# Folding the layer norm's weight and bias into the projections of a two-layer conditioned attention kernel

## The chip, the cores and the metric

The kernel runs on one core of one Trainium2 chip. A core has five engines with a queue of instructions each: TensorE (PE in the profile; its weight loads are listed as PEld), VectorE (DVE), ScalarE (ACT), GpSimd (POOL) and SyncE (SP, which only issues transfers here). The engines run side by side and wait for each other through semaphores. The metric is the time of one execution on the device in microseconds (us); the median of three runs of the kernel before is 432.56 us (431.56 to 432.63).

## The reference

Two blocks run one after the other on x of 4 batches x 512 tokens x 256 features, in float32. Both begin with a layer norm whose weight and bias are arrays of 256 values, and project its result to q, k and v:

```python
xn = _ln(x, ln_w, ln_b)                          # (x - mean) * rsqrt(var + EPS) * w + b
q = xn @ Wq + bq
k = xn @ Wk + bk + (1.0 - src_mask) * -1000000.0
q = softmax(q.reshape(b, t, h, dh), axis=-1)
k = softmax(k.reshape(b, t, h, dh), axis=1)
v = ((xn @ Wv + bv) * src_mask).reshape(b, t, h, dh)
att = einsum('bnhd,bnhl->bhdl', k, v)
y = einsum('bnhd,bhdl->bnhl', q, att).reshape(b, t, d)
scale, shift = split(silu(emb) @ W_emb + b_emb)
hh = _ln(y, ln2_w, ln2_b) * (1.0 + scale) + shift
x = x + silu(hh) @ W_out + b_out
```

This is layer 0 (8 heads of 32, linear attention). Layer 1 has 16 heads of 16 and a full softmax over the 512 keys of a token; its norm, its three projections and everything behind the attention have the same form.

## The kernel before, in words

Tokens lie on the 128 partitions for the norms, features for the products that follow. A batch is 4 tiles of 128 tokens x 256 features; the 256 features make 2 blocks (`f`) of 128.

*Layer 0.* `stage_a(0)` takes batch 0 up to q, k and v: DVE makes the statistics (L773, L780), GpSimd the reciprocal root (`norm`, L466 and L468), DVE the normalised tiles without weight and bias (`norm_apply`, L796), PE turns them (`a_turn`, L1120) into PSUM, and ACT brings each block of 128 features to SBUF as `xn_t` (`take_xn_t`, L542), an Identity activation whose scale is `ln_w` and whose bias is `ln_b`, one value per partition. PE then makes the keys (`a_keys`, L1143) and q with v (`a_qv`, L1149). DVE adds the biases: `bias_col` for the keys together with the mask (L837), `bias_qv0` for q and v (L846). `both(b)` runs the second half of batch b (L1182 is its first step on PE) together with the first half of batch b+1.

*Layer 1* runs in turns of 16 steps. A turn's `side` and `read_side` functions put the norm, the projections and the `xn_t` evictions of the next batch between the attention's score products, exponentials (L652) and row maxima (L961) of the current one.

*The setup* lies in and behind `stage_a(0)`. SyncE issues all loads in one order. `condition` on DVE makes the conditioning vector's SiLU (L748 to L751); `rest_of_setup` on PE multiplies it with both embedding weights (L1098), lets ACT copy the partial sums (L612) and adds them up with a product (L1107); `rest_of_setup` on DVE adds `b_emb` (L757), which releases PE for `both(0)`, and derives the modulation from it. On GpSimd, `plus_bias` (L474) adds the output bias to x, and `clear` then fills the tails of two attention stacks and `v1` (the memsets of L448 and L450) and splits the mask into parts (L455 to L460).

`keep_warm` (L1085) is products of zeros whose result nobody reads.

The orders of the engines' instructions are written out by hand in these functions; nothing reorders them later.

Of the kernel before, what the change touches and what calls it, by code (L numbers as in the profile page):

```python
# [10 lines left out]
P = 128  # L11
# [49 lines left out]
def build(nc, a, out):  # L61
    with ExitStack() as ctx:
# [26 lines left out]
        bias_col = cols[:, 24:30].rearrange("p (i f) -> p i f", f=KT)  # L89
        cond = cols[:, 30:46].rearrange("p (c b) -> p c b", b=B)  # L90
        vec = sb("vec", [P, 5 * D])
        bias_qv0 = vec[:, 0:2 * D]
        bias_v1 = vec[:, 2 * D:3 * D]
        bias_out = vec[:, 3 * D:5 * D].rearrange("p (i d) -> p i d", i=2)
        cond_tanh = sb("cond_tanh", [P, TE // P, B])
# [33 lines left out]
        cond_part = tanh_h  # L129
# [42 lines left out]
        loads = ("cols", "ident", "x_first", "w_k0", "w_qv0", "vectors", "masks", "w_qkv1", "w_emb", "w_out", "x_rest")  # L172
        loaded = {name: sem(f"loaded_{name}") for name in loads}
        s_tanh_c, s_cond_t, s_ident_bf = sem("s_tanh_c"), sem("s_cond_t"), sem("s_ident_bf")
        s_emb_ps, s_setup = sem("s_emb_ps"), sem("s_setup")
        s_setup_pool, s_setup_dve = sem("s_setup_pool"), sem("s_setup_dve")
        s_zeros = sem("s_zeros")
        s_emb_read = sem("s_emb_read")
# [142 lines left out]
        def _(sp):  # L321
# [212 lines left out]
        def _(act):  # L534
# [71 lines left out]
            def stage_a(b):  # L606
# [128 lines left out]
        def _(dve):  # L735
# [9 lines left out]
            def condition():  # L745

                dve.wait_ge(s_tanh_c, 1)
# [4 lines left out]

# [736 lines left out]
```

## Time and profile before

| | |
|---|---|
| median of three runs | 432.56 us (431.56 to 432.63) |
| the profiled execution's own time | 431.56 us |
| its span, first to last instruction | 429.8 us |
| busy share of PE, DVE, ACT, POOL | 91%, 75%, 57%, 21% |
| mean granted clock of TensorE | 0.988 |
| `stage_a(0)` and the setup, up to the first L1182 | 29.03 us of the span |

The span is what the trace covers; the rest of the execution's time lies around it. A busy share is a mean over the whole run, whose stages have different limits, so it does not say by itself which engine a stage waits for: that is read from the chain of waits and the timeline of the stage. A granted clock of 1.00 is TensorE's level of 2.4 GHz, 0.50 is 1.2 GHz.

### The profile page before, as it was taken

What the parts mean: (1) busy time and instruction counts of PE and PEld (TensorE: products, weight loads), DVE (VectorE), ACT (ScalarE), POOL (GpSimd) and SP (SyncE); (2) the same over time, 40 slices, a digit from 0 to 9 for tenths busy, and PEclk for the clock granted to TensorE, in tenths of its full rate; (3) what the DMA queues carried; (4) which work ended last, traced back from release to release, by engine and by line L of the source; (5) the groups of instructions that cost most, each with busy time, mean ns of one, the idle gap of its engine ahead of it and who ended that gap; (6) DMA issues with size and microseconds to landing.
All of it is one profiled execution on the core that took longest, in us unless ns stands there. A gap on an engine that the chain in (4) does not pass through costs nothing.

```text
span 429.8 us, 6491 instructions
## 1 busy us (share of the span) xinstructions
PE 393.2 (91%) x1943; PEld 179.0 (42%) x1943; DVE 323.1 (75%) x694; ACT 245.3 (57%) x431; POOL 89.9 (21%) x82
## 2 busy tenths in 40 slices
PE   6998989899958999999989999988999998899996
PEld 2455564744725223334323435523334532233324
DVE  3798989796377996767888977789878786978123
ACT  2251635416422157876667886577796667667742
POOL 1964031230351010252011142101134100100010
PEclk9899999999989999999999999999999999989999
DMA  8930100000564020256220245620036522000101
GB/s 235 372 102 6 24 0 24 2 1 0 172 188 152 7 74 1 76 172 201 75 75 2 76 137 167 191 77 0 0 123 195 187 62 76 1 2 1 51 0 49
DMA packets 25768, 36.08 MB, mean 84 GB/s; under 512 B 2120, under 2 KB 21000, under 8 KB 25744
## 3 DMA queue, kind: packets, MB, share of 16 engines
q1 hardware_dynamic: 25744, 35.79, 26.4%
q8 instruction: 12, 0.20, 0.2%
q14 instruction: 12, 0.10, 0.1%
HBM read 20.96 MB, written 14.69 MB: 83 GB/s over the span
## 4 chain that ended last, share of the span: by engine, by line
PE 62%; DVE 21%; ACT 6%; issue 6%; POOL 3%; DMA 1%; DVEq 0%; ACTq 0%; SPq 0%; POOLq 0%
PE ps L1326 13%; PE ps L1149 11%; PE ps L1310 10%; PE ps L1281 10%; DVE row_max L961 8%; PE ps L1135 5%; PE ps L1120 3%; PE ps L1143 3%; DVE stats L773 2%; PE ps L1195 2%; ACT probs L652 2%; PE ps L1340 2%; DVE xn_in L796 2%; DVE xn_mid L796 1%; POOL rstd L468 1%
## 5 line engine op out<-in xcount | busy, mean ns | idle before, releaser
L961 DVE TENSOR_REDUCE row_max<-ps 128x1 f32<-128x512 f32 x256 | 167.5, 685 | 45.1 <-PE ps L1281 44.2
L652 ACT ACTIVATE probs<-ps 128x512 f32<-128x512 f32 x256 | 142.1, 594 | 63.1 <-PE ps L1310 62.3
L1281 PE MATMUL ps<-k_stack,q_stack 99*128 99x512 bf16 x256 | 98.3, 384 | 7.7 <-DVE row_max L961 5.8
L1310 PE MATMUL ps<-q_stack,k_stack 101*128 101x512 bf16 x256 | 96.5, 383 | 5.0 <-ACT probs L652 5.0
L1326 PE MATMUL ps<-probs,v 128*32 128x512 f32 x512 | 70.9, 612 | 0.0
L1310 PEld LDWEIGHTS ps<-q_stack,k_stack 101*128 101x128 bf16 x256 | 24.6, 98 | 67.0 <-ACT probs L652 34.5
L1281 PEld LDWEIGHTS ps<-k_stack,q_stack 99*128 99x128 bf16 x256 | 25.0, 98 | 55.6 <-DVE row_max L961 38.0
L466 POOL TENSOR_TENSOR var_eps<-mean_var,eps_col 128x4 f32<-128x4 f32 x15 | 3.0, 199 | 175.6 <-DVE mean_var L780 175.6
L1149 PE MATMUL ps<-w_out,tanh_h 128*128 128x256 f32 x128 | 30.6, 380 | 0.2
L480 POOL TENSOR_TENSOR qk_rest<-qk,qk_part 128x1024 f32<-128x1024 f32 x8 | 17.1, 2136 | 57.2 <-ACT qk_part L567 57.2
L1149 PE MATMUL ps<-w_qv,xn_t 128*128 128x512 f32 x64 | 28.8, 592 | 0.0
L1085 PE MATMUL ps<-zeros 128*128 128x512 bf16 x87 | 27.1, 407 | 1.2 <-DVE zeros L743 1.2
L1149 PEld LDWEIGHTS ps<-w_out,tanh_h 128*128 128x128 f32 x128 | 24.1, 190 | 6.7 <-DVE tanh_h L806 1.8
L483 POOL TENSOR_TENSOR qk_part<-qk_rest,qk_part 128x1024 bf16<-128x1024 f32 x8 | 17.0, 2130 | 41.4 <-ACT qk_part L571 41.4
L542 ACT ACTIVATE xn_t<-ps,cols 128x512 f32<-128x512 f32 x16 | 11.9, 770 | 20.1 <-PE ps L1120 19.5
L1326 PEld LDWEIGHTS ps<-probs,v 128*32 128x32 f32 x512 | 11.2, 108 | 22.9 <-issue 19.2
L578 ACT ACTIVATE probs<-probs,k_negmax 128x512 f32<-128x512 f32 x8 | 5.8, 722 | 26.0 <-DVE k_negmax L839 26.0
L559 ACT ACTIVATE qk<-ps,cols 128x512 f32<-128x512 f32 x16 | 11.0, 687 | 16.8 <-PE ps L1135 16.8
L474 POOL TENSOR_TENSOR x<-x,vec 128x1024 f32<-128x1024 f32 (+1 forms) x8 | 18.9, 2361 | 0.0
L660 ACT COPY max_row<-ps 8x512 bf16<-8x512 bf16 x16 | 8.9, 558 | 16.0 <-PE ps L1294 16.0
L1149 PEld LDWEIGHTS ps<-w_qv,xn_t 128*128 128x128 f32 x64 | 11.9, 190 | 13.9 <-issue 13.9
L1149 PE MATMUL ps<-w_v,xn_t 128*128 128x256 f32 x64 | 16.9, 387 | 0.8 <-ACT qk L559 0.8
(113 smaller groups left out, 500.6 us busy)
## 6 DMA issues: line engine op xcount, KB each, us to landing
scratch<-qk_part SPq DMA_DIRECT2D x16, 384.0 KB, 2.9
q_stack<-scratch SPq DMA_DIRECT2D x16, 384.0 KB
k_stack<-scratch SPq DMA_DIRECT2D x16, 384.0 KB
scratch<-qk_part SPq DMA_DIRECT2D x16, 256.0 KB, 2.5
scratch<-qk_part SPq DMA_DIRECT2D x16, 128.0 KB, 1.8
x<-in_x SPq DMA_DIRECT2D x1, 1536.0 KB, 13.3
out<-x SPq DMA_DIRECT2D x3, 512.0 KB, 3.6
mask_wide<-in_mask_BxSx_fk SPq DMA_DIRECT2D x4, 256.0 KB, 3.3
```

What stands on the lines that cost most here:

```text
L474: nc.gpsimd.tensor_tensor(tokens_of(b), tokens_of(b), bias_out[:, layer:layer + 1, :].to_broadcast([P, NT, D]), ALU.add).then_inc(plus_rea ...
L480: nc.gpsimd.tensor_tensor(qk_rest[:, f, :, :], qk[:, f, :, :], qk_part[:, 0, f, :, :], ALU.subtract).then_inc(rest_ready.sem, 1)
L483: nc.gpsimd.tensor_tensor(qk_part[:, 2, f, :, :], qk_rest[:, f, :, :], qk_part[:, 1, f, :, :], ALU.subtract).then_inc(part2_ready.sem, 1)
L652: nc.scalar.activation(probs[:, s % PROBS, hh, :], ps[:, SCORES + u % 3, :], ACT.Exp).then_inc(probs_ready.sem, 1)
L796: nc.vector.tensor_scalar(xn[m][:, n, :], src[:, n, :], mean_var[m][:, n, 0:1], rstd[m][:, n:n + 1], ALU.subtract, ALU.mult).then_inc(xn_r ...
L961: nc.vector.tensor_reduce(row_max[:, g, n, m:m + 1], ps[:, MAXIMA + i % 2, :], AX.X, ALU.max).then_inc(a_read.sem, 1)
L1085: mm(ps[:, bank, :], zeros[:, 0:P], zeros[:, :], start=True, stop=True)
L1135: last = mm(ps[:, bank, :], wt[:, half, o * P:(o + 1) * P], xn_t[1][:, half, :], start=(half == 0), stop=(half == KT - 1))
L1149: last = mm(out_cols, left[:, f, n * P:(n + 1) * P], wt[:, f, 0:width], start=(f == 0), stop=(f == KT - 1))
L1281: mm(ps[:, MAXIMA + i % 2, :], q_stack[0:K_MAX, h, n * P:(n + 1) * P], k_stack[0:K_MAX, h, :], start=True, stop=True).then_inc(a_ps.sem, 1)
L1310: mm(ps[:, SCORES + u % 3, :], k_stack[0:K_EXP, g * HG + hh, m * P:(m + 1) * P], q_stack[0:K_EXP, g * HG + hh, :], start=True, stop=True). ...
L1326: last = mm(ps[32 * hh:32 * hh + 32, OUTPUT, :], v1[:, m, g * HG + hh, :], probs[:, s % PROBS, hh, :], start=(m == 0), stop=(m == NT - 1))
```

## The change

Since (n * w + b) @ W = n @ (diag(w) W) + b @ W, the norm's weight can be multiplied into the rows of W, and its bias turned into a constant that is added to the projection's bias. The change does this once, on the chip, for the six projections of both layers, and reduces all 16 `xn_t` evictions to plain copies.

- Loads: `consts` (which holds the identity that PE's transposes need) moves behind the three weights of layer 0, which share one semaphore now, and gets two more columns, `sum_sides`.
- DVE, `weights0`: copies `ln_b` into a wide form, 128 columns per value, then does what `condition` did; all of it ahead of the first statistics.
- PE, before the first transposes: `bias_column` (4 products with one column) and `bias_row` (2 products of 512 columns) multiply `ln_b` with layer 0's weights.
- DVE, `biases0`, behind the first `norm_apply`: `gains` multiplies the weights of layer 0 by `ln_w` in place (4 instructions), then two adds make `bias_col` and `bias_qv0`. PE's keys wait for the last of the four (`s_weights0`).
- PE, `rest_of_setup`: `bias_row` for layer 1's v, 4 products for its q and k, and 2 that turn the latter into columns; ACT copies once more in between.
- DVE, `rest_of_setup`: two adds ahead of `emb`, and six instructions of `gains` behind it.

```diff
             load("x_first", x[:, 0, :, :], ...)
+            load("w_k0_qv0", w_k0[:, :, :], rows(a["L0_cond_Wk"]))
+            load("w_k0_qv0", w_qv0[:, :, 0:D], rows(a["L0_cond_Wq"]))
+            load("w_k0_qv0", w_qv0[:, :, D:2 * D], rows(a["L0_cond_Wv"]))
             load("ident", consts[:, :], a["consts"])
-            load("w_k0", w_k0[:, :, :], rows(a["L0_cond_Wk"]))
-            load("w_qv0", w_qv0[:, :, 0:D], rows(a["L0_cond_Wq"]))
-            load("w_qv0", w_qv0[:, :, D:2 * D], rows(a["L0_cond_Wv"]))
...
-                nc.scalar.activation(xn_t[layer][:, f, :], ps[:, bank, :], ACT.Identity, bias=ln_b[:, layer, f:f + 1],
-                                     scale=ln_w[:, layer, f:f + 1]).then_inc(xnt_ready[layer].sem, 1)
+                nc.scalar.copy(xn_t[layer][:, f, :], ps[:, bank, :]).then_inc(xnt_ready[layer].sem, 1)
...
+                act.wait_ge(s_part_ps, 3)
+                nc.scalar.copy(bias_part, ps[:, 5, 0:D]).then_inc(s_part, 1)
...
+            def gains(layer, weights):
+                for f in range(KT):
+                    for wt in weights:
+                        last = nc.vector.tensor_scalar(wt[:, f, :], wt[:, f, :], ln_w[:, layer, f:f + 1], None, ALU.mult)
+                return last
+            def biases0():
+                dve.wait_ge(s_bias0_ps, 1)
+                gains(0, (w_k0, w_qv0)).then_inc(s_weights0, 1)
+                nc.vector.tensor_tensor(bias_col[:, 0, :], ps[:, 4, 0:KT], bias_col_in[:, 0, :], ALU.add)
+                dve.wait_ge(loaded["vectors"], 16)
+                link(nc.vector.tensor_tensor(bias_qv0[:, :], ps[:, 5, :], bias_qv0_in, ALU.add))
...
             def rest_of_setup():
...
-                dve.wait_ge(s_emb_ps, 1)
+                dve.wait_ge(s_bias1_ps, 1)
+                nc.vector.tensor_tensor(bias_col[:, 1:3, :], ps[:, 4, 32:32 + 2 * KT]..., bias_col_in[:, 1:3, :], ALU.add)
+                nc.vector.tensor_tensor(bias_v1[:, :], ps[:, 5, D:2 * D], bias_v1_in, ALU.add)
                 nc.vector.tensor_tensor(emb[:, :, :, :], ps[:, 4, 0:2 * 4 * B]..., ALU.add
-                                        ).then_inc(s_emb_read, 1)
+                                        ).then_inc(s_bias1_read, 1)
+                link(gains(1, (w_q1, w_k1, w_v1)))
...
             def stage_a(b):
+                weights0()
                 st = StageA(b)
                 dve.wait_ge(loaded["x_first"], 16)
                 st.stats()
-                condition()
                 norm_apply(0, b, tokens_of(b))
+                biases0()
                 st.mask()
...
+            def bias_column(to, wt, layer):
+                for o in range(KT):
+                    for f in range(KT):
+                        last = mm(to[:, o:o + 1], wt[:, f, o * P:(o + 1) * P], ln_b[:, layer, f:f + 1], start=(f == 0), stop=(f == KT - 1))
+                return last
+            def bias_row(to, wt, layer):
+                for f in range(KT):
+                    last = mm(to, ln_b_wide[:, layer, f, :], wt[:, f, :], start=(f == 0), stop=(f == KT - 1))
+                return last
...
+                bias_row(ps[:, 5, D:2 * D], w_v1, 1)
+                for side, wt in enumerate((w_q1, w_k1)):
+                    for f in range(KT):
+                        c = KT * side + f
+                        last = mm(ps[32 * c:32 * c + 32, 5, 0:D], ln_b_wide[:, 1, f, 0:32], wt[:, f, :], start=True, stop=True)
+                last.then_inc(s_part_ps, 1)
...
+                pe.wait_ge(s_part, 3)
+                for o in range(KT):
+                    last = mm(ps[:, 4, 32 + o:32 + 2 * KT:KT], bias_part[:, o * P:(o + 1) * P], sum_sides, start=True, stop=True)
+                last.then_inc(s_bias1_ps, 1)
...
+            pe.wait_ge(loaded["w_k0_qv0"], 3 * 16)
+            bias_column(ps[:, 4, 0:KT], w_k0, 0)
+            bias_row(ps[:, 5, :], w_qv0, 0).then_inc(s_bias0_ps, 1)
             pe.wait_ge(loaded["ident"], 16)
...
-                pe.wait_ge(loaded["w_k0"], 16)
+                pe.wait_ge(s_weights0, 1)
                 a_keys(b)
-                pe.wait_ge(loaded["w_qv0"], 2 * 16)
                 a_qv(b, range(NT))
```

Line numbers in the changed kernel are higher: the turning products L1120 are L1176 there, the keys L1143 are L1199, the first step of `both` L1182 is L1238, `gains` is L766.

PE at the start of the program, before (`zeros` is `keep_warm`; `consts,xn_in` are the transposes of the normalised tiles, `xn_t,w_k` the keys):

```order
L1085 MATMUL ps<-zeros 128x512 x15
L1120 MATMUL ps<-consts,xn_in 128x128 [waits xn_ready0,loaded_ident]
L1120 MATMUL ps<-consts,xn_in 128x128 [waits xn_ready0] x3
L1120 MATMUL ps<-consts,xn_in 128x128 x4
L1085 MATMUL ps<-zeros 128x512 x4
L1143 MATMUL ps<-xn_t,w_k 128x512 [waits xnt_ready0,loaded_w_k0]
```

The same place on PE in the changed kernel:

```order
L1114 MATMUL ps<-zeros 128x512 x15
L1122 MATMUL ps<-cols,w_k 128x1 [waits loaded_w_k0_qv0,s_wide,loaded_cols]
L1122 MATMUL ps<-cols,w_k 128x1 x3
L1128 MATMUL ps<-w_qv,ln_b_wide 128x512 x2
L1176 MATMUL ps<-consts,xn_in 128x128 [waits xn_ready0,loaded_ident]
L1176 MATMUL ps<-consts,xn_in 128x128 [waits xn_ready0] x3
L1176 MATMUL ps<-consts,xn_in 128x128 x4
L1114 MATMUL ps<-zeros 128x512 x4
L1199 MATMUL ps<-xn_t,w_k 128x512 [waits xnt_ready0,s_weights0]
```

Six products stand ahead of the transposes now, and the keys wait for `s_weights0` in place of a load.

DVE in `stage_a(0)`, before (`mean_var` are the statistics, `mask_wide` the key mask, `probs` holds the keys there):

```order
L780 BN_AGGR mean_var<-stats 128x2 x4
L748 MEMSET cond_t 128x128 [waits s_tanh_c]
L750 SCALAR_TENSOR_TENSOR cond_t<-cond_tanh,cols 128x4x4 [waits s_setup_dve]
L751 TENSOR_SCALAR cond_t<-cond_t 128x4x4 [waits s_setup_dve]
L796 TENSOR_SCALAR xn_in<-x,mean_var,rstd 128x256 [waits rstd_ready0,stats_ready0]
L796 TENSOR_SCALAR xn_in<-x,mean_var,rstd 128x256 x3
L832 TENSOR_SCALAR mask_wide<-mask_wide 128x512 [waits mask0_loaded]
L837 SCALAR_TENSOR_TENSOR probs<-ps,cols,mask_wide 128x512 [waits k0_ps,loaded_vectors,dve_a]
```

The same stretch in the changed kernel:

```order
L809 BN_AGGR mean_var<-stats 128x2 x4
L825 TENSOR_SCALAR xn_in<-x,mean_var,rstd 128x256 [waits rstd_ready0,stats_ready0]
L825 TENSOR_SCALAR xn_in<-x,mean_var,rstd 128x256 x3
L766 TENSOR_SCALAR w_k<-w_k,cols 128x256 [waits s_bias0_ps]
L766 TENSOR_SCALAR w_qv<-w_qv,cols 128x512
L766 TENSOR_SCALAR w_k<-w_k,cols 128x256
L766 TENSOR_SCALAR w_qv<-w_qv,cols 128x512
L773 TENSOR_TENSOR bias_col<-ps,cols 128x2
L775 TENSOR_TENSOR bias_qv<-ps,vec 128x512 [waits loaded_vectors]
L861 TENSOR_SCALAR mask_wide<-mask_wide 128x512 [waits mask0_loaded,s_setup_dve]
```

The conditioning has moved ahead of the statistics, and the four scalings with two adds stand between the normalised tiles and the mask. GpSimd's list is the same in both kernels: `plus_bias`, the memsets, the parts of the mask.

## Rows read from the trace of the kernel before

**Rows 1.** The page's shares of the chain that ended last, by engine.
```profile
PE 62%; DVE 21%; ACT 6%; issue 6%; POOL 3%; DMA 1%; DVEq 0%; ACTq 0%; SPq 0%; POOLq 0%
```

**Rows 2.** The chain in order of time: start us, us, what.
```profile
11.78 4.78 PE ps L1143 x8
...
29.03 1.10 PE ps L1182 x8
...
33.98 0.41 DVE xn_in L796
...
49.97 3.72 PE ps L1149 x16
```

**Rows 3.** Windows: us, then busy us of PE, PEld, DVE, ACT, POOL; PEclk, DMA share, GB/s.
```profile
10.86:14.13 3.27, 3.27 (x6) 1.18 (x5) 1.87 (x1) 0.64 (x1) 3.21 (x2) 0.50 1.06 407
11.65:28.40 16.75, 16.70 (x63) 7.80 (x62) 14.39 (x18) 5.28 (x12) 16.09 (x10) 0.93 0.79 269
```

**Rows 4.** Timeline, 0 to 24 us: start, us, engine, line; SP and POOL.
```profile
1.65 0.51 SPq L323 DMA_DIRECT2D consts<-in_consts  x1
...
3.19 0.47 SPq L323 DMA_DIRECT2D w_qv<-in_L_cond_Wv  x1
...
10.45 2.35 POOL L474 TENSOR_TENSOR x<-x,vec 128x1024 f32<-128x1024 f32 x1
...
12.86 3.67 POOL L448 MEMSET q_stack<- 32x4096 f32 x1
...
16.59 3.51 POOL L448 MEMSET k_stack<- 32x4096 f32 x1
...
20.15 1.81 POOL L450 MEMSET v<- 128x2048 f32 x1
```

**Rows 5.** The same timeline, DVE.
```profile
8.25 1.38 DVE L796 TENSOR_SCALAR xn_in<-x,mean_var,rstd 128x256 f32<-128x256 f32 x4 [0.99 <-POOL rstd L468]
...
11.21 1.87 DVE L832 TENSOR_SCALAR mask_wide<-mask_wide 128x512 f32<-128x512 f32 x1 [1.58 <-DMA mask_wide<-in_mask_BxSx_fk]
...
18.05 2.07 DVE L819 COPY mask_now<-by_batch 128x4 f32<-128x4 f32 x1
```

**Rows 6.** Timelines of DVE and POOL near 122 us, instruction by instruction.
```profile
122.27 2.50 DVE L796 TENSOR_SCALAR xn_mid<-y,mean_var,rstd 128x256 f32<-128x256 f32 x1 [1.47 <-POOL rstd L468]
122.28 2.34 POOL L474 TENSOR_TENSOR x<-x,vec 128x1024 f32<-128x1024 f32 x1
124.58 2.17 POOL L480 TENSOR_TENSOR qk_rest<-qk,qk_part 128x1024 f32<-128x1024 f32 x1
124.69 2.21 DVE L796 TENSOR_SCALAR xn_mid<-y,mean_var,rstd 128x256 f32<-128x256 f32 x1
```

**Rows 7.** Groups by line and form: busy us, mean ns of one, idle before.
```profile
L981 DVE TENSOR_TENSOR y<-ps,o_rec 128x256 f32<-128x256 f32 x16 | 6.8, 425 | 0.5
...
L542 ACT ACTIVATE xn_t<-ps,cols 128x512 f32<-128x512 f32 x16 | 11.9, 770 | 20.1 <-PE ps L1120 19.5 <-PE ps L1128 0.5
...
L681 ACT COPY o_sb<-ps 128x512 f32<-128x512 f32 x16 | 9.4, 584 | 6.8 <-PE ps L1326 6.8
```

**Rows 8.** What PE waited for: us in total, times, longest.
```profile
PE ps L1135 <- ACT xn_t L542: 0.7, 1, 0.7
```

**Rows 9.** The view of transfers: issue, count, KB, us from issue to landing.
```profile
w_qv<-in_L_cond_Wv SPq DMA_DIRECT2D x1, 256.0 KB, 5.5
...
consts<-in_consts SPq DMA_DIRECT2D x1, 130.0 KB, 3.5
```

**Rows 10.** Timeline, 16 to 29 us, PE.
```profile
16.38 7.03 PE L1149 MATMUL ps<-w_qv,xn_t 128*128 128x512 f32 x16
...
23.34 1.06 PE L1098 MATMUL ps<-qk,cond_t 128*32 128x512 f32 x8
...
26.51 1.84 PE L1107 MATMUL ps<-consts,tanh_h 128*128 128x4 f32 x16
```

**Rows 11.** Timeline, 24 to 52 us, POOL.
```profile
32.13 1.03 POOL L468 TENSOR_TENSOR rstd<-var_eps,minus_half 128x4 f32<-128x4 f32 x1
```

More of the change, by code:

```diff
@@ L70, in counted @@
             return Signal(sem(name), per_batch)
-        consts = sb("consts", [P, 2 * P + B])
+        consts = sb("consts", [P, 2 * P + B + 2])
         ident = consts[:, 0:P]
@@ L76, in build @@
         sum_batches = consts[:, 2 * P:2 * P + B]
+        sum_sides = consts[:, 2 * P + B:2 * P + B + 2]
         ident_bf = sb("ident_bf", [P, P], BF16)
@@ L128, in build @@
             qk_part[:, 0:2, :, :, :].rearrange("p a f s t -> p (a f s t)").bitcast(F32))]
-        cond_part = tanh_h
+        cond_part, bias_part = tanh_h, half_h[:, 0, 0:D]
         mask1_wide = qk_rest[0:B, :, :, :].rearrange("p f s t -> p (f s) t")
@@ L169, in build @@
         SIDE = 7
-        loads = ("cols", "ident", "x_first", "w_k0", "w_qv0", "vectors", "masks", "w_qkv1", "w_emb", "w_out", "x_rest")
+        loads = ("cols", "ident", "x_first", "w_k0_qv0", "vectors", "masks", "w_qkv1", "w_emb", "w_out", "x_rest")
         loaded = {name: sem(f"loaded_{name}") for name in loads}
-        s_tanh_c, s_cond_t, s_ident_bf = sem("s_tanh_c"), sem("s_cond_t"), sem("s_ident_bf")
-        s_emb_ps, s_setup = sem("s_emb_ps"), sem("s_setup")
+        s_tanh_c, s_cond_t, s_wide, s_ident_bf = sem("s_tanh_c"), sem("s_cond_t"), sem("s_wide"), sem("s_ident_bf")
+        s_bias0_ps, s_weights0, s_bias1_ps, s_setup = sem("s_bias0_ps"), sem("s_weights0"), sem("s_bias1_ps"), sem("s_setup")
         s_setup_pool, s_setup_dve = sem("s_setup_pool"), sem("s_setup_dve")
         s_zeros = sem("s_zeros")
-        s_emb_read = sem("s_emb_read")
+        s_bias1_read = sem("s_bias1_read")
         s_last = sem("s_last")
@@ L743, in _, with weights0 @@
             nc.vector.memset(zeros[:, :], 0.0).then_inc(s_zeros, 1)
-            def condition():
+            def weights0():
+                dve.wait_ge(loaded["cols"], 16)
+                nc.vector.tensor_copy(ln_b_wide[:, :, :, :], ln_b[:, :, :].unsqueeze(3).to_broadcast([P, 2, KT, P])
+                                      ).then_inc(s_wide, 1)
                 dve.wait_ge(s_tanh_c, 1)
@@ L845, in take_qv @@
                     dve.wait_ge(qv_ps.sem, qv_ps.at(self.b, n + 1))
-                    nc.vector.tensor_tensor(qv[:, n, :], ps[:, n, :], bias_qv0, ALU.add).then_inc(qv_read.sem, 1)
+                    nc.vector.tensor_tensor(qv[:, n, :], ps[:, n, :], bias_qv0[:, :], ALU.add).then_inc(qv_read.sem, 1)
                 def centre(self, j):
@@ L988, in take_v @@
                 nc.vector.tensor_tensor(v_sum[:, 2 * j:2 * j + 2, :], ps[:, SIDE, :].rearrange("p (n d) -> p n d", d=D),
-                                        bias_v1.unsqueeze(1).to_broadcast([P, 2, D]), ALU.add
+                                        bias_v1[:, :].unsqueeze(1).to_broadcast([P, 2, D]), ALU.add
                                         ).then_inc(v_sum_ready.sem, 1)
@@ L1088, in _ @@
             keep_warm(WARM_START, 7)
+            def bias_column(to, wt, layer):
+                for o in range(KT):
+                    for f in range(KT):
+                        last = mm(to[:, o:o + 1], wt[:, f, o * P:(o + 1) * P], ln_b[:, layer, f:f + 1],
+                                  start=(f == 0), stop=(f == KT - 1))
+                return last
[3 more added lines that the diff above has]
+                return last
             def rest_of_setup():
@@ L1106, in rest_of_setup @@
                         q = (i * 4 + o) * B
-                        last = mm(ps[:, 4, q:q + B], cond_part[:, i, o * P:(o + 1) * P], sum_batches, start=True, stop=True)
-                last.then_inc(s_emb_ps, 1)
-                pe.wait_ge(loaded["w_qkv1"], 3 * 16)
-                pe.wait_ge(loaded["w_out"], 2 * 16)
-                pe.wait_ge(s_emb_read, 1)
+                        mm(ps[:, 4, q:q + B], cond_part[:, i, o * P:(o + 1) * P], sum_batches, start=True, stop=True)
+                pe.wait_ge(s_part, 3)
+                for o in range(KT):
+                    last = mm(ps[:, 4, 32 + o:32 + 2 * KT:KT], bias_part[:, o * P:(o + 1) * P], sum_sides, start=True, stop=True)
+                last.then_inc(s_bias1_ps, 1)
+                pe.wait_ge(loaded["w_out"], 2 * 16)
+                pe.wait_ge(s_bias1_read, 1)
+            pe.wait_ge(loaded["cols"], 16)
+            pe.wait_ge(s_wide, 1)
+            pe.wait_ge(loaded["w_k0_qv0"], 3 * 16)
+            bias_column(ps[:, 4, 0:KT], w_k0, 0)
+            bias_row(ps[:, 5, :], w_qv0, 0).then_inc(s_bias0_ps, 1)
             pe.wait_ge(loaded["ident"], 16)
@@ L1481 @@
     arrays["consts"] = np.concatenate([
-        row[:, None] == row, row[:, None] // DH0 == row // DH0, row[:, None] % 32 == np.arange(B)], axis=1).astype(np.float32)
+        row[:, None] == row, row[:, None] // DH0 == row // DH0, row[:, None] % 32 == np.arange(B),
+        (row[:, None] % 32 == 0) & (row[:, None] // 32 // KT == np.arange(2))], axis=1).astype(np.float32)
     aps = {name: nc.dram_tensor(f"in_{name}", v.shape, mybir.dt.from_np(v.dtype), kind="ExternalInput").ap()
```

16 lines of the change are left out of this document (11 added, 5 removed).

## The prediction, made before the changed kernel ran

> **What bounds the kernel now.** Read the page's shares of the chain first: PE holds 62% of it, DVE 21%, ACT only 6% [rows 1]. ACT is the engine that the change relieves, so its gain is small by that row alone. Next read the chain in order of time [rows 2] over the first 34 us, where the change adds its work: the keys' products (L1143) enter it at 11.78 us (the first begins at 11.65 in the timeline), the first turn of batch 0's second half (L1182) begins at 29.03, and the next batch's normalised tiles at 33.98. The chain takes DVE for most of the time between, but a window from 11.65 to 28.40 shows PE without a gap [rows 3]: the two engines are equally late. So whatever delays the keys, or lengthens PE's list behind them, moves everything after it.
>
> Last read what GpSimd does there and which DVE instructions it holds up [rows 4 to 6]. That decides this case.
>
> **The change, part by part.** The sum is made against the profiled run, 431.56 us, the lowest of the three; their median is 1.00 above it.
>
> *Evictions.* The 16 instructions `xn_t` lose two per-partition operands. L542 takes 0.770 us; a plain copy of the same shape, L681, takes 0.584 [rows 7]. That is 0.19 us each, 3.0 us of ACT in all: the upper bound if every one were on the path, 0 the lower. PE's matmuls waited for an `xn_t` once in the whole run, 0.7 us [rows 8]; a shorter eviction can take 0.19 of that, and what it frees on ACT is time that ACT mostly has. I take 0.4 us gained, nearer to that row.
>
> *Bias products of layer 0.* They stand on PE ahead of the first transposes and wait for the last of three weight loads. Wv was issued at 3.19 [rows 4] and took 5.5 us, so it landed at 8.69 [rows 9]; the 130 KB of `consts` now come behind it. `consts` was issued at 1.65 and took 3.5 us, so it landed at 5.15; the three weights behind it, 768 KB, took 3.54 us from there, so 130 KB are some 0.6 us and Wv lands near 8.1. Then 4 products with one column, in 8 instructions, priced like L1107's, 1.84/16 = 0.115 us each, 0.92 us; then 2 products of 512 columns, in 4 instructions at 7.03/16 = 0.44 us, 1.76 us [rows 10]; with 0.2 us until DVE sees it, they end near 11.0. With Wv at 7.6 to 8.7, and at half the clock for the last piece, 10.4 to 12.0.
>
> *Scaling the layer-0 weights.* Four TENSOR_SCALAR (256, 512, 256, 512 columns, SBUF to SBUF) on DVE wait for that end, since they overwrite what the products read, and the keys now wait for all four. Alone they are cheap: L796 of 256 columns runs at 1.38/4 = 0.345 us [rows 5]. But they meet GpSimd's `plus_bias` L474 (10.45 to 12.80) and the three big memsets behind it, 3.67, 3.51 and 1.81 us [rows 4]. In that stretch the two DVE instructions of one SBUF input waited for exactly these: L832 began at 11.21 and finished at 13.08, 0.28 us behind L474's end, and the copy of four columns, L819, took 2.07 us and ended at 20.12 with the memset of `k_stack` (20.10) [rows 5]. And they take turns: at 122.27 one L796 waited 2.50 us for L474; the next one, queued directly behind it, lost the place to GpSimd's L480 and waited another 2.21 us [rows 6]. Each finished about 0.15 us after GpSimd did. So each of the four pays one GpSimd instruction: 12.80 + 0.15; memset 3.50, + 0.28 = 16.73; memset 3.50, + 0.15 = 20.38; memset 1.81, + 0.28 = 22.47. (3.50 for both big memsets: the first one's 3.67 holds its own wait for L832.) With 0.13 us to PE the keys start at 22.6 instead of 11.65: **10.95 us**. Nothing hides it: PE has only the transposes and four warming products in between, ACT and POOL wait for nobody there.
>
> That a memset holds DVE up rests on L819 alone. The Trainium skill, "SBUF — State Buffer", Who interferes with whom, says that a DVE copy or `tensor_scalar` in its two-port mode and any GpSimd instruction exclude each other for a whole instruction. By that rule the sum stands; were only reading instructions in the way, the time would be that of the second rival.
>
> *Clock.* Before, PE's granted clock was 0.50, the 1.2 GHz level, from 10.86 to 14.13, while PE had been idle or thinly used before it [rows 3]; the keys lost half of 2.48 us by it. Now PE stands idle for some 9 us ahead of the keys, so the keys start at the low level; if it lasts 3.3 us as before, 0.4 us more is lost. Bounds 0 and 2.
>
> *Setup of layer 1 on PE*, behind the last qv product and on the chain: the row for `w_v` is 4 instructions of 256 columns at 3.72/16 = 0.23 us [rows 2], 0.93; the 8 of 32 output rows cost up to 1.06 us, as L1098 with twice the columns [rows 10], 0.5 at least; I take 1.04. The 4 that turn the bias cost 0.46. Together **2.4 us**. ACT's additional copy (0.4 us) runs beside the warming products. On DVE, ahead of the release of PE, come two adds, 0.19 and 0.43 us (L981's price, [rows 7]): **0.6 us**.
>
> *Scaling the layer-1 weights.* 6 x 0.33 = 1.95 us on DVE, behind the add that releases PE and ahead of the next batch's statistics, with GpSimd through by then. The statistics' reader on GpSimd, L468, ended at 33.16 [rows 11], and the tiles that use it began at 33.98 [rows 2], with 0.1 us of handover: 0.72 us of room. **1.2 us** remain.
>
> *Free edits.* The wide copy of `ln_b` and the conditioning now run before x arrives at 4.8, while DVE idles. `ident` comes later, but PE is at the bias products until then.
>
> Sum: 10.95 + 0.4 + 2.4 + 0.6 + 1.2 - 0.4 = 15.15, so 446.7 beside the profiled run and, with the 1.0 by which the median lies above it, **447.7 us**.
>
> **The rivals.**
>
> *One or two gains slip ahead of `plus_bias`.* If Wv lands below 7.5, the bias ends before 10.45, and the first gain is past before L474: the last one then follows the memset of `k_stack`, at 20.4, 445.6 us; two ahead, at 16.9, 442. Against it: 11.0 is the better estimate of the end.
>
> *The four run in one go* once it is DVE's turn, at 12.80, or the memsets do not bar them. Then 2 x 0.33 + 2 x 0.46 = 1.6 us, keys at 14.5, 2.9 us late instead of 10.95, and no clock term: 446.7 - 8.05 - 0.4 = 438.3, with the median's 1.0 **439.3**. Against it stands the second wait of [rows 6]; for it, that there GpSimd's next instruction waited for nothing, while each memset waits 0.06 us for the one before it. The Trainium skill, "VectorE: DVE Perf Modes", Two Vector instructions with no wait between them, lets such a pair start overlapped unless the second is held, which would favour this rival. The trace has that overlap (the second L796 starts 0.08 us before the first ends), and the second still waited.
>
> *Faster.* The bias products fill PE's idle stretch, the clock stays up (1.24 us back), every eviction counts (3.0), and the additions cost their least (0.93 + 0.5 + 0.46 on PE, 0.5 + 0.5 on DVE, 2.9 together). That is -1.3 us, 430.3 beside the profiled run and 431.3 as a median, if the scaling is done by 11.65, the point from which it decides. It would need the weights some 1 us earlier than [rows 9] gives and nothing of GpSimd between: against it speak [rows 9] and [rows 4 to 6].
>
> *No difference:* the same with half of the evictions on the path, 432 to 434.
>
> **How the numbers follow.** Measurements of this kernel tell 0.3%, 1.3 us, from no change. Chances: the forecast 0.62, 445.5 to 451 (the clock's bound above it, and a bias end past 12.80, which shifts each wait by one memset and ends the last at 22.5 to 24.7); gains slipping ahead 0.12, 441 to 445.5; in one go 0.16, 437 to 441; no difference 0.05; faster 0.05. The range from 438.5 to 451.0 leaves out the last two and the low edge of the third. Slower 0.90, same 0.05, faster 0.05.
>
> **What would show it.** In the new trace: the bias products ending at 10.4 to 12.0; four L766 rows of about 2, 3.5, 3.5 and 2 us, each ending just behind a GpSimd instruction; first key product at 20 to 25 with a low granted clock; L1238 some 14 us later than L1182 was; from there on the same distances as before. It is wrong if the four rows are short, if GpSimd is held up by them instead, or if the stretch from the keys to L1238 shrinks because DVE meets no more of GpSimd's work in it.

## The result and the profile after

The changed kernel takes **445.51 us** (442.48 to 446.91, 4 runs) beside 432.58 us of the kernel before (431.56 to 432.63, 4 runs). The ratio, which takes in all 23 runs of the changed kernel, is 1.0317, 95% interval 1.0272 to 1.0362; the two medians alone give 1.0299. The forecast was 447.7 us, from 438.5 to 451.0. The profiled run of the changed kernel took 446.91 us with a span of 445.0; it is the slowest of its four, and the profiled run of before (431.56) was the fastest of its own. So the two profiled runs differ by 15.35 us, the medians by 12.9. The steps below are read from the traces.

First the page's shares of the chain, which answer to [rows 1], then the chain in order of time over the first 49 us, which answers to [rows 2] (start us, us, what):

```profile
PE 62%; DVE 20%; issue 7%; ACT 6%; POOL 3%; DMA 1%; SPq 0%; DVEq 0%; ACTq 0%; POOLq 0%
```

```profile
2.71 4.79 DMA w_qv<-in_L_cond_Wv
...
8.66 1.84 PE ps L1128 x4
...
10.52 1.82 DVE w_k L766
12.35 3.66 issue
16.00 3.68 DVE w_k L766
19.68 2.03 DVE w_qv L766
...
21.75 6.12 PE ps L1199 x8
...
42.88 1.20 PE ps L1238 x8
...
48.93 0.42 DVE xn_in L825
```

The shares hide the change, since 15 us are 3% of the span. The chain shows it: the third weight lands at 7.50, the bias products end at 10.50, and from there to 21.71 the chain is DVE at the layer-0 weights (3.66 us of the second one it calls "issue"). The keys (L1199) start at 21.75 and not at 11.65 [rows 3]. The second half's first turn (L1238, L1182 before) starts at 42.88 and not at 29.03, the next batch's normalised tiles at 48.93 and not at 33.98 [rows 2].

What holds DVE stands in the timeline of DVE and GpSimd over the same stretch, as in [rows 4, 5] (start us, us, engine, line):

```profile
9.83 2.36 POOL L479 TENSOR_TENSOR x<-x,vec 128x1024 f32<-128x1024 f32 x1
...
10.52 1.82 DVE L766 TENSOR_SCALAR w_k<-w_k,cols 128x256 f32<-128x256 f32 x1 [0.98 <-PE ps L1128]
...
12.25 3.54 POOL L453 MEMSET q_stack<- 32x4096 f32 x1
12.27 3.81 DVE L766 TENSOR_SCALAR w_qv<-w_qv,cols 128x512 f32<-128x512 f32 x1
...
15.85 3.67 POOL L453 MEMSET k_stack<- 32x4096 f32 x1
16.00 3.68 DVE L766 TENSOR_SCALAR w_k<-w_k,cols 128x256 f32<-128x256 f32 x1
...
19.59 1.84 POOL L455 MEMSET v<- 128x2048 f32 x1
19.60 2.10 DVE L766 TENSOR_SCALAR w_qv<-w_qv,cols 128x512 f32<-128x512 f32 x1
...
21.93 1.92 POOL L460 TENSOR_SCALAR qk_rest<-qk_rest 4x512 f32<-4x512 f32 x1
...
22.40 0.43 DVE L861 TENSOR_SCALAR mask_wide<-mask_wide 128x512 f32<-128x512 f32 x1
```

Each of the four scalings ends just behind one GpSimd instruction: 12.34 behind 12.19, 16.08 behind 15.79, 19.68 behind 19.52, 21.70 behind 21.43. The four take 11.2 us; alone, as a later run shows, they take 1.4. GpSimd is hardly held up: its four instructions follow each other with gaps of 0.06 to 0.07 us, and the memset of `k_stack` takes 3.67 us in place of 3.51 [rows 4]. Not every GpSimd instruction holds DVE up: the mask, right behind, takes 0.43 us while GpSimd's L460 runs (the last two rows).

Behind the keys the distances are nearly those of before. The rows of PE's timeline, for [rows 10], and the windows (us, then busy us of PE, PEld, DVE, ACT, POOL; PEclk, DMA share, GB/s), for [rows 3]:

```profile
21.75 6.12 PE L1199 MATMUL ps<-xn_t,w_k 128*128 128x512 f32 x8 [9.54 <-DVE w_qv L766]
27.71 7.03 PE L1205 MATMUL ps<-w_qv,xn_t 128*128 128x512 f32 x16
...
39.46 1.84 PE L1155 MATMUL ps<-consts,tanh_h 128*128 128x4 f32 x16
```

```profile
16.00:18.00 2.00, 0.00 (x0) 0.00 (x0) 2.00 (x2) 0.00 (x0) 2.00 (x1) 0.60 1.10 355
...
21.75:27.87 6.12, 6.12 (x9) 2.73 (x10) 2.47 (x5) 0.71 (x2) 5.67 (x7) 0.60 0.30 105
...
46.00:47.00 1.00, 1.00 (x7) 1.00 (x6) 0.96 (x9) 0.84 (x1) 0.04 (x1) 0.50 0.00 0
```

With PE idle, its granted clock falls to the 1.2 GHz level (0.50 from 18 us on) while it waits, and the keys run mostly at it: 5.96 us from the first key product to the first of L1205, against 4.73 before (16.38 [rows 10] less 11.65). A second stretch at 0.50 lies near 44 to 47 us, where before the clock was full. From 48.93 to about 113 us the two traces keep the same distance, 14.95 us.

The relief that the change was to bring is there, and small. The group of the evictions, and the one row where PE waited for them, for [rows 7, 8]:

```profile
L547 ACT COPY xn_t<-ps 128x512 f32<-128x512 f32 x16 | 8.9, 581 | 21.1 <-PE ps L1176 20.6 <-PE ps L1184 0.5
```

```profile
PE ps L1191 <- ACT xn_t L547: 0.5, 1, 0.5
```

One eviction takes 581 ns in place of 770, 3.0 us less in all; PE's one wait for it is 0.5 us in place of 0.7. ACT waits 21.1 us ahead of these copies and waited 20.1 ahead of the evictions before [rows 7], so it had time to spare there already.

### The profile page after: what moved, and what is told of

Same layout as the page of the kernel before. It is cut to its first block, busy times and chain, and to the rows that moved or that the text cites. A ratio compares the mean times of both kernels' runs of the same rounds, so it can differ in the third digit from the quotient of the medians.

```text
span 445.0 us, 6566 instructions
## 1 busy us (share of the span) xinstructions
PE 401.5 (90%) x1971; PEld 184.4 (41%) x1971; DVE 330.9 (74%) x709; ACT 243.0 (55%) x432; POOL 89.8 (20%) x82
## 4 chain that ended last, share of the span: by engine, by line
PE 62%; DVE 20%; issue 7%; ACT 6%; POOL 3%; DMA 1%; SPq 0%; DVEq 0%; ACTq 0%; POOLq 0%
PE ps L1381 12%; PE ps L1205 12%; PE ps L1365 9%; PE ps L1336 9%; DVE row_max L990 8%; PE ps L1191 4%; PE ps L1199 3%; DVE stats L802 2%; PE ps L1176 2%; PE ps L1251 2%; ACT probs L658 2%; POOL rstd L473 2%; PE ps L1395 1%; DVE xn_in L825 1%; DVE xn_mid L825 1%
## 5 line engine op out<-in xcount | busy, mean ns | idle before, releaser
L1205 PE MATMUL ps<-w_out,tanh_h 128*128 128x256 f32 x128 | 30.6, 380 | 0.2
L1205 PE MATMUL ps<-w_qv,xn_t 128*128 128x512 f32 x64 | 28.8, 592 | 0.0
L1205 PEld LDWEIGHTS ps<-w_out,tanh_h 128*128 128x128 f32 x128 | 24.1, 190 | 6.7 <-DVE tanh_h L835 1.8
L1199 PE MATMUL ps<-xn_t,w_k 128*128 128x512 f32 x32 | 16.9, 678 | 9.5 <-DVE w_qv L766 9.5
L1381 PEld LDWEIGHTS ps<-probs,v 128*32 128x32 f32 x512 | 11.2, 108 | 22.5 <-issue 18.4
L547 ACT COPY xn_t<-ps 128x512 f32<-128x512 f32 x16 | 8.9, 581 | 21.1 <-PE ps L1176 20.6
L563 ACT ACTIVATE qk<-ps,bias_col 128x512 f32<-128x512 f32 x16 | 11.0, 687 | 16.8 <-PE ps L1191 16.8
L1205 PE MATMUL ps<-w_v,xn_t 128*128 128x256 f32 x64 | 17.5, 397 | 0.8 <-ACT qk L563 0.8
```

What stands on the lines that cost most here:

```text
L1199: last = mm(ps[:, bank, :], wt[:, f, o * P:(o + 1) * P], xn_t[0][:, f, :], start=(f == 0), stop=(f == KT - 1))
L1205: last = mm(out_cols, left[:, f, n * P:(n + 1) * P], wt[:, f, 0:width], start=(f == 0), stop=(f == KT - 1))
L1381: last = mm(ps[32 * hh:32 * hh + 32, OUTPUT, :], v1[:, m, g * HG + hh, :], probs[:, s % PROBS, hh, :], start=(m == 0), stop=(m == NT - 1))
```

## The experiments

A ratio is that of the comparison's own timed runs and need not be the exact quotient of two medians. The theory: DVE's scalings from SBUF to SBUF and GpSimd's instructions take turns, so each of the four scalings pays one GpSimd instruction, and all else is small. The rivals: the four wait once and run in one go; or the loss lies in the products, the adds and the clock. Runs named together had the same runs of before beside them: the first four 431.50 us (430.40 to 434.00, 9 runs), the next four 432.31 (428.99 to 434.62, 29 runs), the last three 432.52 (429.95 to 435.62, 17 runs).

**The scalings of layer 0 on ACT.** The same four, as activations ahead of the first `xn_t`:

```diff
             def stage_a(b):
+                act.wait_ge(s_bias0_ps, 1)
+                for f in range(KT):
+                    for wt in (w_k0, w_qv0):
+                        last = nc.scalar.activation(wt[:, f, :], wt[:, f, :], ACT.Copy, scale=ln_w[:, 0, f:f + 1])
+                last.then_inc(s_weights0, 1)
                 take_xn(b)
...
                 dve.wait_ge(s_bias0_ps, 1)
-                gains(0, (w_k0, w_qv0)).then_inc(s_weights0, 1)
```

> The changed kernel with layer 0's four weight scalings on ACT (a copy with a per-partition scale) in place of DVE; same place, same data, GpSimd untouched. If the scalings are late because each DVE instruction waits for one GpSimd instruction, ACT does the four in some 2.3 us right behind the bias products (10.5 us), the xn_t copies follow, and the first key product starts at 14 us in place of 21.75; time 435.5 to 437.5 us. If they are late because of what stands ahead of them (loads, bias products on PE), the keys stay near 21.75 and the time near 445.5.

Measured: 437.70 us (435.77 to 438.29), ratio 1.0138 (1.0098 to 1.0179). Its chain in order of time, and the row of DVE's mask from its timeline:

```profile
10.15 0.51 ACT w_k L614
...
11.67 0.61 ACT w_qv L614
...
13.38 3.67 PE ps L1203 x8
```

```profile
12.55 3.54 DVE L865 TENSOR_SCALAR mask_wide<-mask_wide 128x512 f32<-128x512 f32 x1 [1.65 <-DMA mask_wide<-in_mask_BxSx_fk]
```

On ACT, beside the same GpSimd work, the four take 2.1 us and the keys start at 13.38. It is the meeting of DVE and GpSimd that costs, not the scaling. It hits what DVE does next instead: the mask's one instruction takes 3.54 us, where PE does not wait for it yet.

**The memsets in pieces.** Each of the two memsets of L453 becomes eight of 512 columns; the work stays the same:

```diff
                 for stack in (q_stack, k_stack):
-                    link(nc.gpsimd.memset(stack[SPLIT:P, :, :].rearrange("p h t -> p (h t)").bitcast(F32), TWO_ONES))
+                    tail_of = stack[SPLIT:P, :, :].rearrange("p h t -> p (h t)").bitcast(F32)
+                    for i in range(8):
+                        last = nc.gpsimd.memset(tail_of[:, i * 512:(i + 1) * 512], TWO_ONES)
+                    link(last)
```

> The changed kernel with each of the two big memsets on GpSimd (3.5 us) cut into eight pieces of some 0.45 us, no waits between the pieces. If DVE and GpSimd take turns instruction by instruction, the second to fourth scaling each wait for one piece only: first scaling done at 12.35, the last near 14.4, keys at 14.5, time 436 to 437.5 us. If GpSimd keeps the place until its list is through, or DVE's wait is a matter of bytes written, the keys stay at 19 to 22 and the time at 443 to 447.

Measured: 437.81 us (436.52 to 440.23), ratio 1.0147 (1.0097 to 1.0198). The chain:

```profile
10.46 1.03 DVE w_k L769
...
12.34 0.82 DVE w_qv L769
...
13.78 0.76 DVE w_qv L769
...
14.58 5.40 PE ps L1202 x8
```

The bias products end at 10.44, and the first scaling still waits for `plus_bias`, which ends at 12.27 (the chain gives part of this wait to "issue"). The other three now take 0.6 to 0.8 us, each with the wait for one small memset in it, and the keys start at 14.58. If DVE waited once and then ran through, the size of the memsets would not matter; if it waited for GpSimd's whole list, the pieces would change nothing. Turns by instruction are what is left of these theories.

**GpSimd held back.** `plus_bias` and the memsets wait for the scalings:

```diff
                 pool.wait_ge(loaded["vectors"], 16)
+                pool.wait_ge(s_weights0, 1)
                 plus_bias(0, b)
```

> The changed kernel with GpSimd's bias add and memsets of the first batch held back until the scaling is done. Turns theory: the four scalings run in 1.3 us from 10.5, keys near 12.1, as early as the xn_t copies let them; that is 0.45 us later than in the kernel before, and what is left of the loss is the setup of layer 1 (about 2.5 us on PE and DVE) less up to 1.2 us of clock: 433.5 to 436 us, unless the memsets, now later, hold up DVE's work on the keys by one more turn (then up to 438). If contention is not the cause: 445 or more, since GpSimd's work ends later.

Measured: 434.04 us (433.25 to 435.43), ratio 1.0057 (1.0026 to 1.0088). Rows of its timeline, DVE and GpSimd:

```profile
10.89 0.35 DVE L767 TENSOR_SCALAR w_k<-w_k,cols 128x256 f32<-128x256 f32 x1 [1.51 <-PE ps L1129]
...
12.57 2.35 POOL L479 TENSOR_TENSOR x<-x,vec 128x1024 f32<-128x1024 f32 x1
13.00 2.21 DVE L862 TENSOR_SCALAR mask_wide<-mask_wide 128x512 f32<-128x512 f32 x1
14.98 3.67 POOL L453 MEMSET q_stack<- 32x4096 f32 x1
15.24 0.75 DVE L867 SCALAR_TENSOR_TENSOR probs<-ps,bias_col,mask_wide 128x512 f32<-128x512 f32 x1
```

Alone, the four end at 12.30, 1.4 us behind the first one's start, and the keys start at 12.6. One wait on another engine takes the ratio from 1.0317 to 1.0057: of the 13.7 us by which the change is slower (0.0317 of 431.5), 11.2 go with this collision and the clock that it costs; 2.5 are left. The split is not exact: the keys run at the full clock here (3.67 us), which the kernel before reaches only in part [rows 3], and the mask meets GpSimd instead (13.00). The last row shows which DVE work is spared: L867 reads its scores from PSUM and only the mask from SBUF, and runs its 0.75 us beside a memset. The reduction behind it (L869, SBUF to SBUF) takes its 0.69 us beside the same memset. The Trainium skill, "SBUF — State Buffer", Who interferes with whom, makes the same division: of DVE's instructions with one SBUF input, only those in a two-port mode and a GpSimd instruction exclude each other. The rows agree for `plus_bias` and for memsets of 32 partitions. They do not for GpSimd's L460: beside it DVE's mask took 0.43 us in the changed kernel, and here its cast L780 took 0.21 us (25.59, while L460 ran from 24.45 to 26.37). Why L460 is no bar was not tried.

**PE kept warm.** Forty more products of zeros ahead of the keys, five ahead of the wait for `s_bias1_read`:

```diff
-                keep_warm(WARM_NORM, 7)
+                keep_warm(WARM_NORM + 40, 7)
                 pe.wait_ge(s_weights0, 1)
...
+                keep_warm(5, 7)
                 pe.wait_ge(s_bias1_read, 1)
```

> The changed kernel with 40 more warming products while PE waits for the scaled weights and 5 while it waits for DVE's adds behind the setup; nothing else moves. If the low granted clock (0.50 from some 17 to 26.7 us, and again near 43.8 to 47.2) costs what the trace suggests, the eight key instructions take 3.6 us in place of 6.1, and the first DVE product of batch 0's second half comes 1.1 us sooner: 442 to 443.5 us, and less spread from run to run than the 442.5 to 446.9 of the changed kernel. If the clock plays no part: 445.5 as before. Either way the keys still start at 21.7.

Measured: 444.30 us (441.92 to 447.00), ratio 1.0318 (1.0274 to 1.0362), not told apart from the change. As a test of the clock's price by time it failed, because in the profiled run, the fastest, forty products were too many: the last scaling ended at 16.91 but PE was at them until 20.40. The trace is worth reading for two other things. From its timeline:

```profile
10.07 0.35 DVE L766 TENSOR_SCALAR w_k<-w_k,cols 128x256 f32<-128x256 f32 x1 [0.63 <-PE ps L1128]
...
10.34 0.48 DVE L766 TENSOR_SCALAR w_qv<-w_qv,cols 128x512 f32<-128x512 f32 x1
10.43 2.60 POOL L479 TENSOR_TENSOR x<-x,vec 128x1024 f32<-128x1024 f32 x1
...
38.72 1.09 PE L1239 MATMUL ps<-consts,probs 128*128 128x128 f32 x8
...
44.33 1.38 DVE L825 TENSOR_SCALAR xn_in<-x,mean_var,rstd 128x256 f32 x4 [0.56 <-POOL rstd L473]
```

Here two scalings slipped ahead of `plus_bias`, and the last one ended with the first big memset: the first rival of the prediction, seen in one run. And with the clock full, the stretch from L1239 to the next tiles takes 5.61 us, with GpSimd's rstd ending the wait, as DVE's longer list would have it: 0.66 us more than the 4.95 before [rows 2].

**Layer 1 without its scalings.** The ACT version, less `gains(1, ...)`, to price the six scalings; layer 1 then lacks the norm's weight:

```diff
-                link(gains(1, (w_q1, w_k1, w_v1)))
                 dve.wait_ge(s_bias1_read, 1)
```

> The kernel with layer 0's scalings on ACT, with the six scalings of layer 1's weights left out (layer 1 then lacks the norm's weight). If the prediction's 1.2 us for them holds, the stretch from the first L1182 product to the next batch's first normalised tile falls from 6.0 us to 4.95, as in the kernel before, and the time by 1.0 us to some 436.5. If it is the low granted clock there that holds PE (0.50 near 33 to 36 us), the stretch stays at 5.8 to 6.1 whenever the clock is low there, and the time with it.

Measured: 437.21 us (434.61 to 437.64), ratio 1.0108 (1.0066 to 1.0151), which lies within the interval of the ACT version. The stretch in question, from its timeline and a window:

```profile
32.03 1.97 PE L1241 MATMUL ps<-consts,probs 128*128 128x128 f32 x8 [1.08 <-DVE emb L789]
...
34.87 1.03 POOL L473 TENSOR_TENSOR rstd<-var_eps,minus_half 128x4 f32<-128x4 f32 x1
...
37.92 1.38 DVE L828 TENSOR_SCALAR xn_in<-x,mean_var,rstd 128x256 f32 x4
```

```profile
33.00:34.00 1.00, 1.00 (x6) 1.00 (x5) 1.00 (x4) 0.00 (x0) 0.00 (x0) 0.50 0.00 0
```

GpSimd's rstd is ready at 35.90, 2 us before the tiles start, and the stretch is still 5.89 us. PE, at half its clock, holds it. So in this stretch two things are late side by side: PE at the low clock, and DVE's scalings. Taking one away shows the other.

**The copies alone.** The kernel before, with the evictions as plain copies, so that the norm's weight and bias are left out:

```diff
-                nc.scalar.activation(xn_t[layer][:, f, :], ps[:, bank, :], ACT.Identity, bias=ln_b[:, layer, f:f + 1],
-                                     scale=ln_w[:, layer, f:f + 1]).then_inc(xnt_ready[layer].sem, 1)
+                nc.scalar.copy(xn_t[layer][:, f, :], ps[:, bank, :]).then_inc(xnt_ready[layer].sem, 1)
```

> The kernel before with the 16 xn_t evictions as plain copies and nothing else changed: the norm's weight and bias are left out of the computation. This prices the gain alone. Forecast of the prediction: 0.4 us (bounds 0 and 3.0); the changed kernel's trace shows 0.2, all of it at the one eviction that PE waited for, near 100 us. So 0 to 0.6 us under the kernel before. If ACT's time in layer 1 mattered, 1.5 us or more.

Measured: 432.17 us (430.65 to 433.95, 12 runs), ratio 0.9990 (0.9969 to 1.0011). Were its setup free, folding could bring at most some 0.3%, and may bring nothing.

**Can the start of the kernel before be mended?** The keys of before lose time to the low clock, and DVE's mask stands behind GpSimd [rows 3, 5]. Three versions of the kernel before: 27 warming products in place of 16 at the start (the first pair of lines); the same with the memsets of `q_stack` and `v1` moved to the start, where GpSimd idles, so that only the long one of `k_stack` is left behind `plus_bias`; and that with five warming products ahead of the second half (the last added line).

```diff
-        WARM_START, WARM_NORM, WARM_PARTS, WARM_EARLY, WARM_LAST_NORM, WARM_LAST_TANH = 16, 4, 6, 5, 16, 8
+        WARM_START, WARM_NORM, WARM_PARTS, WARM_EARLY, WARM_LAST_NORM, WARM_LAST_TANH = 27, 4, 6, 5, 16, 8
...
             link(nc.gpsimd.memset(eps_col[:, :], EPS))
+            link(nc.gpsimd.memset(q_stack[SPLIT:P, :, :].rearrange("p h t -> p (h t)").bitcast(F32), TWO_ONES))
+            link(nc.gpsimd.memset(v1[:, :, :, :], 0.0))
...
-                for stack in (q_stack, k_stack):
+                for stack in (k_stack,):
...
-                link(nc.gpsimd.memset(v1[:, :, :, :], 0.0))
...
+                keep_warm(5, 7)
                 pe.wait_ge(s_emb_read, 1)
```

> The kernel before with 11 more warming products at the start, so that PE is busy up to its first transposes at 8.8 us. If the clock that was 0.50 from 10.86 to 14.13 stays up, the eight key instructions take 3.6 us in place of 4.7, so PE gains 1.1 us; but DVE was as late as PE behind the keys, being held up by GpSimd's memset and mask parts, so of that only 0 to 0.5 us should arrive: 0 to 0.5 us under the kernel before. If DVE's waits do not count, 1.1 us.

> The same with GpSimd's memsets of the q stack and of v1 moved to the first 6.5 us, where GpSimd idles and DVE has no work that they can hold up; only the memset of the k stack stays behind the bias add, and the mask's parts come 5.4 us sooner. If taking turns is what makes DVE late behind the keys, both waits go and the whole 1.1 us of clock arrives: 0.8 to 1.4 us under the kernel before, the fastest of all. If not, as the run before.

> The quiet kernel without folding (more warming at the start, memsets of the q stack and of v1 at the start) with 5 more warming products while PE waits for the conditioning sum. In the quiet kernel's trace the clock fell to 0.50 near 30.5 to 33.5 us and the stretch from the first L1182-type product to the next batch's first normalised tile took 6.0 us in place of 4.95. If the thin use of PE before it is the cause, the clock stays at 1.00, the stretch is 4.95 again and the time 0.8 to 1.1 us lower than the quiet kernel's, 1.5 to 2.5 us under the kernel before. If not, as the quiet kernel.

Measured, 12 runs each: 432.70 us, ratio 1.0005 (0.9978 to 1.0033), for the warming; 430.49 us, 0.9968 (0.9943 to 0.9993), with the memsets moved too; 430.94 us, 0.9972 (0.9947 to 0.9997), with the second warming as well. The timeline of the first, then that of the second, with the keys, DVE's mask and the second half's first turn:

```profile
11.58 3.67 PE L1143 MATMUL ps<-xn_t,w_k 128*128 128x512 f32 x8 [0.33 <-ACT xn_t L542]
...
12.57 3.62 DVE L832 TENSOR_SCALAR mask_wide<-mask_wide 128x512 f32<-128x512 f32 x1 [3.00 <-DMA mask_wide<-in_mask_BxSx_fk]
...
28.52 1.96 PE L1182 MATMUL ps<-consts,probs 128*128 128x128 f32 x8 [1.47 <-DVE emb L757]
```

```profile
11.65 3.67 PE L1144 MATMUL ps<-xn_t,w_k 128*128 128x512 f32 x8 [0.33 <-ACT xn_t L543]
...
12.22 0.43 DVE L833 TENSOR_SCALAR mask_wide<-mask_wide 128x512 f32<-128x512 f32 x1 [2.59 <-DMA mask_wide<-in_mask_BxSx_fk]
...
27.81 1.09 PE L1183 MATMUL ps<-consts,probs 128*128 128x128 f32 x8 [0.68 <-DVE emb L758]
```

In both the keys take 3.67 us and not 4.78 [rows 2]. That the added products did this is not shown: in the trace of the copies alone, with 16 of them, the keys take 3.67 us too. In the first, DVE's mask waits out a memset, and of 1.1 us saved on PE only 0.5 arrive (28.52 for 29.03). In the second 1.2 us arrive (27.81). The mask takes 0.43 us there, as it starts 0.18 us ahead of the memset that is left, but that does not decide: in the third trace it waits that memset out (3.50 us), and the add that releases the second half (L757 in the first) still starts at 27.17, as in the second (27.16), and not at 27.90. What the second and third share is that GpSimd is through with the mask's parts near 23 us and not at 28.5, so DVE's cast ahead of that add takes 0.22 us and not 1.17. Warming and moved memsets together bring 0.3%, warming alone nothing that can be told; that both are needed, as PE and DVE were equally late, is likely, but the memsets were not moved alone. The last version keeps the clock full through the next stretch (4.90 us from its L1184 to the tiles, and 6.02 without) but its time cannot be told from the second's.

**Folding with everything above.** The change, with scalings on ACT, the memsets at the start, 22 warming products there and five ahead of the second half, and `weights0` (the wide copy of `ln_b` and the conditioning) behind the first statistics. Its lines beyond those shown:

```diff
             def stage_a(b):
-                weights0()
                 st = StageA(b)
                 dve.wait_ge(loaded["x_first"], 16)
                 st.stats()
+                weights0()
                 norm_apply(0, b, tokens_of(b))
```

> The change with all that the runs so far showed to be in its way removed: layer 0's scalings on ACT, the memsets of the q stack and of v1 at the start, the conditioning behind the statistics as in the kernel before, more warming at the start and while PE waits for the adds. What is left should be the work that folding itself puts on the path: keys some 1.8 us later than the quiet kernel's 11.65, 2.1 us of layer 1's bias products, 0.4 us of adds and 0.7 us of its scalings, less 0.2 us of evictions: 4.5 to 5 us above the quiet kernel with warming, 2.5 to 3.5 above the kernel before. If folding were free once nothing collides, it would lie below the kernel before.

Measured: 438.19 us (435.79 to 439.16), ratio 1.0125 (1.0080 to 1.0170), some 5.4 us above before (0.0125 of 432.5) and 2 to 3 more than expected. The keys start at 14.04, and in spite of the added products the clock falls again behind them: the first turn takes 1.91 us, and the stretch from there to the tiles 6.06. So the five warming products behind which the clock stayed full in the last of the three versions above did not keep it full here. No version of folding that ran came down to the kernel before.

**The change once more**, for a second trace:

> The changed kernel once more, for a second profile. Its times differ by up to 6 us from run to run (441.3 to 447.8) where the kernel before differs by some 3. If that is decided at the start, by whether the first or second scaling comes ahead of GpSimd's bias add (as in the warmed kernel, where two did), then a run near 442 to 444 has its last scaling done at 17 to 20.5 us and one near 446 to 448 at 21.6 or later. If it is only the clock, the scalings end at 21.6 in any run.

Measured: 448.84 us in one run. Its chain:

```profile
2.71 6.16 DMA w_qv<-in_L_cond_Wv
...
22.86 6.67 PE ps L1199 x8
...
44.22 0.35 DVE w_k L766
...
50.04 0.42 DVE xn_in L825
```

The weight landed 1.4 us later than in the first trace, at 8.87, `plus_bias` started 1.1 us later (10.95 for 9.83), the keys too, and the run is 1.9 us longer. And here the clock stayed full behind the keys, and the chain runs through the six scalings and rstd: 5.54 us from L1238 (44.50) to the tiles, 0.59 more than before.

## Why the prediction held, and which steps did not

| step | predicted us | measured us |
|---|---|---|
| keys start later | 10.95 | 10.10 |
| clock of the keys | 0.4 | 1.23 |
| bias products of layer 1 on PE | 2.4 | 2.08 |
| adds on DVE ahead of PE | 0.6 | 0.44 |
| scalings of layer 1 | 1.2 | 1.10, by another cause |
| evictions | -0.4 | -0.2 |

The measured column is the difference of the traces from one row to the next: 21.75 less 11.65; 27.71 less 16.38 and then less 10.10; 39.46 less 26.51, less the 11.33 so far, and 0.46 for the last four products; 42.88 less 29.03, less 13.41; 48.93 less 33.98, less 13.85; and one wait of 0.5 for 0.7. They add up to 14.75 of the 15.35 us between the profiled runs. That 15.15 was forecast for these 15.35 is in part luck: the keys' delay was 0.85 too high and their clock 0.83 too low, and the profiled run was the slowest of its four; the median lies 2.2 us under the forecast's 447.7. The other 0.6 us lie in layer 1, where short falls of the clock come at other places in each trace; which of them belong to the change was not tried.

**The turns** are shown: on ACT, in pieces, and with GpSimd held back, the price goes as the theory has it, and the rival of one go falls. The Trainium skill, "VectorE: DVE Perf Modes", Two Vector instructions with no wait between them, lets an instruction that is not held start before the one ahead of it is done, and the trace has that: the second scaling starts at 12.27, while the first ends at 12.34. It lost its turn all the same.

**The size of the keys' delay** was 0.85 too high, and 0.61 of it is that GpSimd's `plus_bias` ended at 12.19 and not at 12.80: the vector for it is loaded in the same queue and came sooner. The four waits shift with it. The third weight also came sooner than I took, at 7.50, just under my low bound of 7.6; but the bias products ended at 10.50, behind the start of `plus_bias`, so the first scaling waited for that anyway. In the second trace `plus_bias` ended at 13.31 and the last scaling at 22.82. So the start differs from run to run by when loads land, and part of the spread of the changed kernel's times (441.26 to 447.82 in 23 runs) is likely this; how much was not measured.

**The clock** is the step that failed in size, inside its bounds of 0 to 2. I took over the 3.3 us at the low level from before; after 9.5 us of idleness the keys were at it for 4.9 of their 6 us (and in the second trace for 6.0 of 6.5). I also did not ask what the clock does behind the keys.

**The layer-1 scalings** are the step that failed in its reason. The amount is right by chance: in the first trace PE at 0.50 from 44 to 47 us sets the 1.10, and DVE's list alone is worth 0.59 to 0.66 (the second trace, and the warm run). The six took 0.26 us each, 1.57 in all, and not 1.95 (6 x 0.33 is 1.98); I had taken L796's 0.33, which reads two pointers per instruction, for an instruction that reads one. That the second pointer makes the difference was not tried.

**The layer-1 products** were 0.3 lower because the eight of 32 output rows took 0.57 us in the chain and not 1.04; nearer to my lower end of 0.5. **The evictions** came to half of what I took, and alone cannot be measured at all.

**The rivals:** the gains that slip ahead of `plus_bias` were seen once, in the run with warming products. That the change would be faster needed the scaling done by 11.65; with GpSimd held back it was done at 12.30, and even then the kernel was 0.6% slower.

## What to carry to other kernels

Before one-off work on the way to the first product is given to DVE, look at what GpSimd has queued there: here each DVE scaling from SBUF to SBUF paid one GpSimd addition or memset, whatever its own length, so four short ones cost 10 us; ACT, a wait on GpSimd, or shorter GpSimd instructions took more than half of the loss away. Price a relief by what waits for it (0.7 us here), not by what it saves on its engine (3.0 us). Where two engines are equally late, expect little from freeing one: more warming alone brought nothing, warming and moved memsets 0.3%.

## What was not expected of the hardware

The clock's loss often moves rather than goes. In the kernel before, the keys ran partly at 0.50 and the next stretch of small products, 29 to 34 us, at 1.00. In the kernels where the keys took 3.6 to 3.7 us at the full clock, that next stretch mostly fell: 0.72 with the scalings on ACT, 0.72 with GpSimd held back, 0.71 with copies alone, 0.72 with the memsets moved (windows of 5 or 6 us). But in the first trace of the change, and with the memsets in pieces, both were low (0.72 in the second stretch of each). Where five warming products stood ahead of it, it stayed full in two versions (4.90 us in place of 6.02, and the run with forty more) and fell in one, folding with everything. Without them PE did the same ahead of it in the kernel before as in the others: some 2 us of products with few columns, and 0.7 to 2.0 us of waiting for DVE. So what had gone before those may decide too; how was not settled, and each version has only one trace or two.
